# Four graph layers on eight cores: transfers on two queues, W2's column sums by TensorE, GAT and GCN in plain fp32, GCN's bias in PSUM, and unused products between TensorE's steps

## The chip, the cores and the metric

The kernel runs on the 8 cores of one Trainium2 chip, each with 8 of the 64 graphs and a copy of all weights; the cores exchange nothing. The metric is the device time in microseconds of the slowest core. The engines are TensorE (PE, with PEld for its weight loads), VectorE (DVE), ScalarE (ACT), GpSimd (POOL) and SyncE (SP), which issues DMAs.

## The reference

x is 64 graphs x 128 nodes x 256 features, adj is 64 x 128 x 128 with values from 0.05 to 1 or zero. All is fp32. Four layers follow one another; each is x = layernorm(x + L(x)):

```python
# L0, hypergraph: H = adj != 0, w = adj's first row; P(v) = Dinv * H (Binv * H^T v)
h = relu(P(x @ W1.T) + b1)
h = layer_norm(h) * gamma + beta
L0 = P(h @ W2.T) + b2 + x
# L1, GAT: e = leaky_relu(Wh a1 + (Wh a2)^T), masked where adj <= 0.5, softmax over axis 1
Wh = x @ W
L1 = elu(softmax(where(adj > 0.5, e, -9e15), axis=1) @ Wh)
# L2, GCN: A = max(adj != 0, I), d = rsqrt(row sums of A)
L2 = tanh((d * A * d) @ (x @ W) + b)
# L3, linear attention
q, k = split(x @ Wqk); v = x @ Wv
L3 = softmax(mask * sum(q * (adj @ (k * mask)), axis=features) / 16, axis=nodes) * v
```

## The kernel before

**Layout and order.** A core's 8 graphs are four groups (`:0` to `:3`) of two. Each engine has one list of steps with the group behind the colon: PE_ORDER, DVE_ORDER, ACT_ORDER, POOL_ORDER (lines 7 to 43), which `run` (line 1042) walks once, so every engine takes its steps strictly in the written order. All tiles live for the whole kernel; a step waits on semaphores (`s_...`) that count groups, and on `l_...` for loads. PSUM is 8 banks, two for each group (2g and 2g+1); banks 6 and 7 also serve the preparation of weights until group 3 needs them. SP issues all loads in one list (lines 256 to 272): adj, diag, b1, x, W1, gamma, beta, W2, b2, nodemask, GAT's weights, GCN's, layer 3's. At the end SP stores each group when its last norm is done.

**Products.** A product of features with weights is made from parts in reduced fp32 (`fp32r`): the operand's high part (a copy rounded to fp32r), and its low part (operand less high part), both of the features and of the weights, and three products hi*hi, hi*lo, lo*hi are added in PSUM (`split_product`, line 286). ScalarE writes the high part of what TensorE left in PSUM (`high_part`, line 785), DVE subtracts for the low part (`low_part`, line 592), and weights get theirs once: W1, W2, GAT, GCN and UV (layer 3). Products of plain fp32 tiles (adj, softmax, transposes) are single calls, and show as two records each in the trace.

**Start.** For each group `HT_of` (DVE) makes the 0/1 incidence and its column counts and Binv, `HTB_of` (POOL) scales it, `Dn_cols` (PE) makes the sums for D and the degrees, `D_inv` (DVE) the reciprocals, `deg_rsqrt` (POOL, a pow) d = deg^-0.5, `S_product` (PE) H B^-1 H^T, `S_of` (ACT) copies it, `D_rows` (PE) spreads Dinv along rows, and `PT_of` (DVE) makes P transposed. `warm` (line 298) is an unused product of 256 columns that keeps TensorE at work; there are 6. In POOL_ORDER `deg_rsqrt:0` stands before `HTB_of:0`.

**Layer 0.** px (PE) = X^T PT; its high and low part; h (PE, 24 products) with W1; r_of (ACT) the relu; r_high (ACT), r_low_front (DVE), r_low_back (POOL); y (PE, 24 products) with W2. The layer norm is folded in: gamma into W2 (`gamma_W2`, ACT), W2's columns made mean-free (`W2_sum` DVE, `W2_sums` PE, `W2_center` DVE), beta as a row `beta_w2` (`beta_W2` ACT, `beta_sum` POOL). The square's sums go by r_sq (ACT), sq_sum (POOL), ss (PE), h_mean2 (ACT), h_var (DVE) and h_rstd (POOL); y_of (DVE) scales, py (PE) applies P, v0 (DVE) adds the residual and takes the statistics, scale0 (POOL) makes rstd and -mean*rstd, and norm0 writes X, its first graph on DVE (line 629), its second on ACT (line 908). W2's path is W2_center, W2_high (ACT), W2_low (POOL, 1032 elements), y:0.

**Layer 1 (GAT).** x1T (PE, transposes), x1_high (ACT), x1_low (DVE), wh (PE, 12 split products with WGAT), wh_cols (ACT), wh1_rows (PE), score_of (ACT), leaky (DVE), e_exp (ACT), e_rec (DVE), wh_scaled (ACT), hp (PE), h_neg and h_exp (ACT) and v1 (DVE) for the elu, v1_sum (POOL), v1_stat (DVE), scale1, norm1.

**Layer 2 (GCN).** `ATd_of` (ACT) scales A by d along one side; nx (PE) = X^T ATd, nx_high, nx_low, agg (PE, 12 split products with WGCN), `agg_b` (DVE) scales by d and adds the bias, tanh (ACT), v2_sum (POOL), v2_stat (DVE), scale2, norm2.

**Layer 3.** x3T, x3_high, x3_low, z = adj X (PE), u and v (PE, 12 split products each), uz (DVE) the node's weight, wrow, w_max, p_exp, p_row, pcols, p_cols the softmax, v3 (DVE), scale3, norm3, and the store.

Of the kernel before, what the change touches and what calls it, by code (L numbers as in the profile page):

```python
# [7 lines left out]
    Dn_cols:0 warm:0 Dn_cols:1 warm:1 D_rows:0 S_product:0 S_product:1 warm:2 Dn_cols:2 D_rows:1 warm:3 px:0 px:1  # L8
    D_rows:2 S_product:2 warm:4 warm:5 h:0 px:2 W2_sums wa_product h:1 Dn_cols:3 qk_product y:0 ss:0 S_product:3
    D_rows:3 h:2 py:0 px:3 y:1 ss:1 h:3 py:1 x1T:0 y:2 ss:2 wh:0 wh1_rows:0 x1T:1 py:2 y:3 ss:3 wh:1 x1T:2 wh1_rows:1  # L10
    hp:0 py:3 wh:2 wh1_rows:2 hp:1 x1T:3 hp:2 nx:0 wh:3 agg:0 wh1_rows:3 nx:1 hp:3 agg:1 nx:2 x3T:0 z:0 agg:2 nx:3 u:0
    x3T:1 agg:3 z:1 wrow:0 u:1 v:0 x3T:2 wrow:1 z:2 pcols:0 u:2 x3T:3 v:1 pcols:1 z:3 u:3 wrow:2 v:2 wrow:3 pcols:2 v:3
# [5 lines left out]
    r_low_front:1 PT_of:3 v0:0 mask_of:3 px_low:3 r_low_front:2 h_var:1 y_of:1 norm0:0 v0:1 x1_low:0 norm0:1 h_var:2
    y_of:2 r_low_front:3 v0:2 leaky:0 x1_low:1 h_var:3 e_rec:0 norm0:2 y_of:3 x1_low:2 leaky:1 v1:0 e_rec:1 v0:3
    leaky:2 v1_stat:0 smask_cols norm0:3 e_rec:2 v1:1 norm1:0 x1_low:3 v1_stat:1 nx_low:0 v1:2 norm1:1 agg_b:0 leaky:3  # L20
    v1_stat:2 e_rec:3 v2_stat:0 nx_low:1 norm1:2 v1:3 agg_b:1 norm2:0 v1_stat:3 nx_low:2 x3_low:0 v2_stat:1 norm1:3
    agg_b:2 norm2:1 nx_low:3 uz:0 v2_stat:2 x3_low:1 agg_b:3 norm2:2 w_max:0 uz:1 v2_stat:3 p_row:0 x3_low:2 w_max:1
# [5 lines left out]
    GAT_high x2_of:1 r_sq:0 r_of:1 r_high:1 uv_raw x2_of:2 h_mean2:0 r_sq:1 ATd_of:0 S_of:3 r_of:2 r_high:2 px_high:3
    h_mean2:1 r_sq:2 GCN_high norm0:0 r_of:3 ATd_of:1 x1_high:0 adjTm_of:0 r_high:3 h_mean2:2 norm0:1 ATd_of:2
    wh_cols:0 r_sq:3 x1_high:1 x2_of:3 score_of:0 UV_high adjTm_of:1 e_exp:0 h_mean2:3 norm0:2 wh_scaled:0 wh_cols:1  # L30
    x1_high:2 score_of:1 h_neg:0 h_exp:0 e_exp:1 wh_cols:2 wh_scaled:1 score_of:2 e_exp:2 h_neg:1 h_exp:1 norm0:3
    wh_scaled:2 norm1:0 x1_high:3 nx_high:0 wh_cols:3 h_neg:2 h_exp:2 norm1:1 score_of:3 tanh:0 e_exp:3 nx_high:1
# [1061 lines left out]
```

## Time and profile before

| | us |
|---|---|
| median of 3 runs | 117.75 (117.59 to 118.93) |
| the profiled execution's own time | 117.83 |
| its span on the slowest core (7) | 115.8 |
| spans of the 8 cores | 111.9 to 115.8 |
| PE, DVE, ACT, POOL busy | 93.5, 71.0, 70.0, 69.8 |

The span runs from the first to the last instruction on one core; the device time has some 2 us more around it. Busy time of PE counts modelled ends of pipelined products, so a better measure of one record is the distance from its start to the next one's. "L292" is line 292 of the kernel, and a helper's line is shared by all that call it (L292 is every split product but y). Names that end in a letter and a digit lose the digit (W1's raw tile is `raw_w`, its high part `w_hi`). The granted clock is TensorE's, as a share of 2.4 GHz; its two levels are 1.0 and 0.5.

### The profile page before, as it was taken

The page shows a single profiled execution, that of the slowest core. Times are in us where ns is not written, and L with a number is a line of the kernel's source. Part 1 is how long each engine was busy: PE and PEld are TensorE (multiplying, and loading weights), DVE is VectorE, ACT ScalarE, POOL GpSimd, SP SyncE. Part 2 cuts the span into 40 slices and gives each one's busy share as a digit, 9 for nine tenths or more (in the row PEclk, how much of TensorE's full clock was granted, in tenths as well). Part 3 has the DMA queues.
Part 4 walks back from the last instruction along what each step waited for, and adds up shares of the span by engine and source line. Part 5 has one row for each costly group of instructions (what it writes and reads, how often), then busy time and mean ns, then how long its engine had stood idle before and what let it go on. Part 6 is the DMA issues. An engine that isn't in the chain of part 4 may idle for free.

```text
span 115.8 us, 2066 instructions; the slowest of 8 cores (111.9 to 115.8 us)
## 1 busy us (share of the span) xinstructions
PE 93.5 (81%) x636; PEld 85.5 (74%) x636; DVE 71.0 (61%) x251; ACT 70.0 (60%) x167; POOL 69.8 (60%) x120
## 2 busy tenths in 40 slices
PE   0069999999999999989997299929979999999100
PEld 0057997999999999978996179818859997998000
DVE  1064439881207745638676954784795989988850
ACT  4000518989977649869888862984875557541230
POOL 2006760659969969789688898475687354421440
PEclk9999999999999999999999958985999999999975
...
DMA packets 5339, 5.65 MB, mean 49 GB/s; under 512 B 1104, under 2 KB 4432, under 8 KB 5200
## 3 DMA queue, kind: packets, MB, share of 16 engines
...
q8 instruction: 5, 0.08, 0.3%
q14 instruction: 6, 0.05, 0.2%
HBM read 4.47 MB, written 1.05 MB: 48 GB/s over the span
## 4 chain that ended last, share of the span: by engine, by line
PE 28%; POOL 17%; issue 15%; DVE 12%; ACT 12%; POOLq 7%; DMA 5%; DVEq 1%
PE ps L292 8%; DMA adjT<-in_adj_t 5%; POOL rstd L1019 4%; POOLq L1005 4%; PE ps L445 3%; PE ps L300 3%; PE ps L391 3%; POOL r_lo L953 2%; POOL VY L1004 2%; PE ps L455 2%; DVE FT_lo L595 2%; ACT score L869 2%; POOL w_lo L948 2%; PE ps L337 2%; POOL VY L1006 2%
## 5 line engine op out<-in xcount | busy, mean ns | idle before, releaser
L788 ACT ACTIVATE FT_hi<-ps 128x512 fp32r<-128x512 f32 x16 | 9.4, 594 | 8.6 <-PE ps L414 3.0
L595 DVE TENSOR_TENSOR FT_lo<-ps,FT_hi 128x512 fp32r<-128x512 f32 x16 | 10.8, 679 | 5.2 <-ACT FT_hi L788 5.2
L619 DVE BATCH_NORM_STATS2 bn<-VY 128x6 f32<-128x256 f32 x32 | 12.0, 417 | 1.3 <-issue 0.4
L1019 POOL TENSOR_TENSOR rstd<-vare,neg_half 128x2 f32<-128x2 f32 x16 | 11.2, 702 | 2.3
L908 ACT ACTIVATE X<-VY,nmr,rstd 128x256 f32<-128x256 f32 x16 | 9.4, 594 | 4.5 <-POOL nmr L1022 4.4
L1017 POOL TENSOR_TENSOR vare<-mv,eps 128x2 f32<-128x2 f32 x16 | 3.4, 213 | 12.4 <-DVE mv L622 12.3
L292 PE MATMUL ps<-wuv_hi,FT_hi 128*128 128x256 f32 x32 | 9.7, 304 | 0.1
L292 PE MATMUL ps<-FT_hi,w_hi 128*128 128x256 f32 x32 | 9.3, 291 | 0.2 <-DVE w_lo L555 0.2
L391 PE MATMUL ps<-w_hi,r_hi 128*128 128x258 f32 x32 | 9.5, 295 | 0.0
L391 PE MATMUL ps<-w_lo,r_hi 128*128 128x258 f32 x32 | 9.1, 283 | 0.0
L391 PE MATMUL ps<-w_hi,r_lo 128*128 128x258 f32 x32 | 9.0, 282 | 0.0
L337 PEld LDWEIGHTS ps<-adjT,HT 128*128 128x128 f32 x16 | 3.7, 296 | 7.2 <-DVE HT L561 6.9
L292 PE MATMUL ps<-FT_lo,w_hi 128*128 128x256 f32 x32 | 9.0, 281 | 0.0
L292 PE MATMUL ps<-FT_hi,w_lo 128*128 128x256 f32 x32 | 9.0, 281 | 0.0
L292 PE MATMUL ps<-wuv_hi,FT_lo 128*128 128x256 f32 x32 | 9.0, 281 | 0.0
L292 PE MATMUL ps<-wuv_lo,FT_hi 128*128 128x256 f32 x32 | 9.0, 280 | 0.0
L337 PE MATMUL ps<-adjT,HT 128*128 128x2 f32 x16 | 3.2, 306 | 6.9 <-DVE HT L561 6.9
L445 PE MATMUL ps<-VY,score 128*128 128x256 f32 x16 | 6.2, 528 | 2.7 <-ACT VY L877 2.7
L982 POOL TENSOR_TENSOR dinv<-deg,neg_half 128x2 f32<-128x2 f32 x4 | 2.8, 698 | 8.8 <-DVE deg L574 8.8
L783 ACT ACTIVATE S<-ps 128x256 f32<-128x256 f32 x4 | 1.5, 376 | 10.7 <-PE ps L348 10.7
L629 DVE TENSOR_SCALAR X<-VY,mv,rstd 128x256 f32<-128x256 f32 x16 | 6.6, 415 | 2.3 <-POOL rstd L1019 2.2
L988 POOL TENSOR_TENSOR VY<-VY 128x512 f32<-128x512 f32 x4 | 5.2, 1296 | 4.0 <-DVE VY L684 4.0
...
## 6 DMA issues: line engine op xcount, KB each, us to landing
...
```

The source lines that it names most:

```text
L292: last = mm(dst, left(s, k), right(w, k), start=k == 0 and n == 0, stop=k == KD - 1 and n == len(PARTS) - 1)
L337: last = mm(ps[:, 2 * g + 1, G * N + 2 * q:G * N + 2 * q + 2], HT[:, g, q, :], adjT[:, g, q, 0:N + 1:N], start=True, stop=True)
L391: mm(ps[:, 2 * g + q, 0:D + 2], R[s][:, g, k, q, :], W2[w][:, k, :], start=k == 0 and n == 0, stop=k == KH - 1 and n == len(PARTS) - 1)
L445: last = mm(rows_of(g, 0)[:, q, :], score[:, g, q, :], Y[:, g, q, :], start=True, stop=True)
L595: T.tensor_tensor(FT[1][:, g, :, :, :], chunks_of(g, bank), FT[0][:, g, :, :, :].bitcast(fp32), ALU.subtract).then_inc(s_ftlo[layer], 1)
L619: T.bn_stats(bn6[:, layer, g, q, :], V[:, g, q, :])
L629: last = T.tensor_scalar(X[:, g, q, :], V[:, g, q, :], mv[:, layer, g, q, 0:1], rstd[:, layer, g, q:q + 1], ALU.subtract, ALU.mult)
L788: A(FT[0][:, g, :, :, :], chunks_of(g, bank), ACT.Copy).then_inc(s_fthi[layer], 1)
L908: A(X[:, g, G - 1, :], V[:, g, G - 1, :], ACT.Identity, scale=rstd[:, layer, g, G - 1:G], bias=nmr[:, layer, g, G - 1:G]).then_inc(s_xna[l ...
L988: P.tensor_tensor(V[:, g, :, :], V[:, g, :, :], Y[:, g, :, :], ALU.add).then_inc(s_v1, 1)
L1005: pool.drain()
L1019: P.tensor_tensor(rstd[:, layer, g, :], vare[:, layer, g, :], neg_half[:], ALU.pow).then_inc(s_rstd[layer], 1)
```

## The change

- **Transfers.** ScalarE's queue issues x, gamma, W2 and beta before ScalarE's first step. SP issues the first four graphs' adj (256 KB), then W1, diag, the other four graphs' adj, b1, and the rest. HT, the mask and adjTm wait for the half of adj that they read.
- **W2.** TensorE takes the sums over W2's rows itself, weighted with gamma/512 and beta: eight plain products of 256 columns whose stationary side is one column spread over 128. `gamma_W2`, `beta_W2`, `beta_sum` and `W2_sum` go; `W2_center` now multiplies by gamma and subtracts in four DVE steps.
- **GAT and GCN.** ScalarE copies the features once (`x1_copy`, `nx_copy`) and wh and agg are plain fp32 products with the raw weights; their high and low parts of features and weights go.
- **GCN's bias.** A product of two rows puts the bias into PSUM before agg adds to it, and tanh reads PSUM; `agg_b` goes. d now scales ATd from both sides: `d_rows` (PE) spreads d along rows, and `ATd_of` moves from ACT to DVE and multiplies with both. x1T waits for it.
- **Unused products.** 16 `spare` products of 256 columns (four for each group) go into the group's second bank, and there are 13 `warm` instead of 6, five of them before anything has landed.
- **Orders.** All four lists are new; HTB_of:0 stands first on GpSimd after `identity`.

```diff
 PE_ORDER = """
+    warm:0 warm:1 warm:2 warm:3 warm:4 Dn_cols:0 warm:5 warm:6 warm:7 Dn_cols:1 S_product:0 D_rows:0 warm:8 warm:9
+    S_product:1 px:0 warm:10 D_rows:1 Dn_cols:2 warm:11 S_product:2 warm:12 px:1 h:0 wa_product W2_sums h:1 D_rows:2
+    qk_product Dn_cols:3 px:2 y:0 ss:0 S_product:3 D_rows:3 h:2 px:3 py:0 spare0:0 y:1 ss:1 d_rows:0 h:3 py:1 y:2 x1T:0
+    ss:2 spare0:1 d_rows:1 wh:0 x1T:1 wh1_rows:0 py:2 y:3 ss:3 wh:1 spare0:2 wh1_rows:1 d_rows:2 py:3 hp:0 spare0:3
+    d_rows:3 x1T:2 hp:1 spare2:0 wh:2 spare1:0 wh1_rows:2 x1T:3 spare2:1 spare1:1 wh:3 hp:2 wh1_rows:3 nx:0 spare1:2
+    spare2:2 agg:0 hp:3 spare2:3 nx:1 spare1:3 spare3:0 agg:1 spare3:1 nx:2 x3T:0 z:0 agg:2 u:0 nx:3 spare3:2 x3T:1
+    agg:3 wrow:0 u:1 z:1 x3T:2 spare3:3 pcols:0 v:0 wrow:1 z:2 x3T:3 u:2 v:1 pcols:1 z:3 wrow:2 u:3 v:2 wrow:3 pcols:2
+    v:3 pcols:3
 DVE_ORDER = """
+    const HT_of:0 HT_of:1 loops D_inv:0 PT_of:0 D_inv:1 HT_of:2 px_low:0 PT_of:1 W1_low W2_cols HT_of:3 px_low:1
+    mask_of:0 D_inv:2 r_low_front:0 W2_center wa_cols PT_of:2 px_low:2 bias_rows D_inv:3 h_var:0 r_low_front:1 PT_of:3
...
 POOL_ORDER = """
+    identity HTB_of:0 AT_of:0 HTB_of:1 deg_rsqrt:0 HTB_of:2 AT_of:1 xb_of:0 AT_of:2 xb_of:1 r_low_back:0 HTB_of:3
+    xb_of:2 sq_sum:0 W2_low sq_sum:1 h_rstd:0 deg_rsqrt:1 xb_of:3 r_low_back:1 deg_rsqrt:2 r_low_back:2 sq_sum:2
...
-            sp.dma_start(flat_adj[:, :, 0:N], adj_t).then_inc(l_adj, 16)
+            sp.dma_start(flat_adj[:, 0:half, 0:N], adj_t[:, 0:half, :]).then_inc(l_adj[0], 16)
+            sp.dma_start(raw_w1[:], rows(w1_t)).then_inc(l_w1, 16)
             sp.dma_start(diag[:].rearrange("p g q -> p (g q)"), diag_t).then_inc(l_diag, 16)
+            sp.dma_start(flat_adj[:, half:NGRAPH, 0:N], adj_t[:, half:NGRAPH, :]).then_inc(l_adj[1], 16)
...
+            act.dma_start(X[:].rearrange("p g q d -> p (g q) d"), x).then_inc(l_x, 16)
+            act.dma_start(gamma_sb[:], gamma_cols).then_inc(l_w2, 16)
+            act.dma_start(raw_w2[:], w2_t.rearrange("(k p) n -> p k n", p=N)).then_inc(l_w2, 16)
+            act.dma_start(beta_sb[:], beta_cols).then_inc(l_w2, 16)
...
+            def plain_product(dst, left, right, added_to=None):
+                for k in range(KD):
+                    last = mm(dst, left(k), right(k), start=k == 0 and added_to is None,
+                              stop=k == KD - 1 and added_to in (None, G - 1))
+            def spare(g):
+                mm(ps[:, 2 * g + 1, 0:D], ones[:, 0:N], ones[:], start=True, stop=True)
             def W2_sums():
+                pe.wait_ge(s_wcols, 1)
+                pe.wait_ge(l_w2, 16 * 3)
+                for n, cols in enumerate((gamma_mean, beta_sb)):
+                    for k in range(KH):
+                        last = mm(ps[:, PREP_BANKS[0], n * D:(n + 1) * D], cols[:, k:k + 1].to_broadcast([N, N]), raw_w2[:, k, :],
+                                  start=k == 0, stop=k == KH - 1)
+            def d_rows(g):
+                pe.wait_ge(s_y, done(g))
+                pe.wait_ge(s_dinv, done(g))
+                for q in range(G):
+                    last = nc.tensor.transpose(squares_of(g, 1)[:, q, :], dinv[:, g, q:q + 1].to_broadcast([N, N]), ident[:])
             def agg(g):
+                pe.wait_ge(s_bias, 1)
+                mm(rows_of(g, 0), neg_ones[:], neg_bias[:].unsqueeze(1).to_broadcast([2, G, D]), start=True, stop=False)
+                pe.wait_ge(s_ft[2], done(g))
+                for q in range(G):
+                    last = plain_product(rows_of(g, 0)[:, q, :], lambda k: FTP[:, g, k, q, :], lambda k: raw_gcn[:, k, :], q)
...
             def W2_center():
+                for k in range(KH):
+                    last = T.scalar_tensor_tensor(raw_w2c[:, k, 0:D], raw_w2[:, k, :], gamma_sb[:, k:k + 1],
+                                                  ps[:, PREP_BANKS[0], 0:D], ALU.mult, ALU.subtract)
+                T.tensor_copy(beta_w2[:], ps[:, PREP_BANKS[0], D:2 * D]).then_inc(s_w2, 1)
+            def ATd_of(g):
+                dve.wait_ge(s_AT, done(g))
+                dve.wait_ge(s_drow, done(g))
+                for q in range(G):
+                    last = T.scalar_tensor_tensor(ATd[:, g, q, :], AT[:, g, q, :], dinv[:, g, q:q + 1], squares_of(g, 1)[:, q, :],
+                                                  ALU.mult, ALU.mult)
...
             def tanh(g):
-                act.wait_ge(s_aggb, done(g))
-                A(V[:, g, :, :], V[:, g, :, :], ACT.Tanh).then_inc(s_th, 1)
+                act.wait_ge(s_agg, done(g))
+                A(V[:, g, :, :], rows_of(g, 0), ACT.Tanh).then_inc(s_th, 1)
```

## Rows read from the trace of the kernel before

**Rows 1.** The cores: span and mean granted clock.
```profile
core 5: 111.9 us, clock 0.969
...
core 7: 115.8 us, clock 0.952
```

**Rows 2.** The page's 40 slices of the span: granted clock in tenths of full speed.
```profile
PEclk9999999999999999999999958985999999999975
```

**Rows 3.** Windows: length, then PE, PEld, DVE, ACT, POOL busy, PEclk, DMA share, GB/s.
```profile
2.90:20.30 17.40, 13.21 (x65) 11.57 (x66) 8.04 (x43) 4.81 (x11) 6.08 (x12) 1.00 0.91 254
...
18.00:57.00 39.00, 38.40 (x298) 36.70 (x298) 22.56 (x56) 32.15 (x75) 29.99 (x37) 1.00 0.05 15
57.00:66.00 9.00, 6.80 (x44) 5.65 (x42) 6.96 (x29) 7.81 (x25) 7.04 (x13) 1.00 0.00 0
66.00:82.00 16.00, 12.74 (x68) 11.16 (x69) 9.43 (x29) 10.14 (x25) 11.56 (x20) 0.79 0.00 1
82.00:107.00 25.00, 23.94 (x178) 21.75 (x177) 21.72 (x80) 14.22 (x36) 12.07 (x28) 1.00 0.02 8
```

**Rows 4.** Timeline of the start: start, length, engine, line, operation.
```profile
6.32 0.29 DVE L561 TENSOR_SCALAR_CACHE_REDUCE HT<-adjT 128x128 f32<-128x128 f32 x1 [5.00 <-DMA adjT<-in_adj_t]
...
8.14 0.15 DVE L550 TENSOR_SCALAR no_loop<-diag 128x8 f32<-128x8 f32 x1
...
9.31 0.14 DVE L572 TENSOR_SCALAR Dsafe<-ps 128x2 f32<-128x2 f32 x1
...
9.85 0.16 DVE L579 SCALAR_TENSOR_TENSOR Dinv<-ps,Drec 128x2 f32<-128x2 f32 x1
...
10.36 1.18 POOL L971 TENSOR_TENSOR HTB<-HT,Binv 128x256 f32<-128x256 f32 x2
...
18.15 1.22 DVE L555 TENSOR_TENSOR w_lo<-raw_w,w_hi 128x1024 fp32r<-128x1024 f32 x1
...
19.51 0.36 PE L292 MATMUL ps<-FT_hi,w_hi 128*128 128x256 f32 x1 [0.21 <-DVE w_lo L555]
```

**Rows 5.** Timeline of the end.
```profile
107.09 0.38 PE L505 MATMUL ps<-ident,prow 2*128 2x2 f32 x2
...
112.28 0.60 ACT L908 ACTIVATE X<-VY,nmr,rstd 128x256 f32<-128x256 f32 x1 [1.74 <-POOL nmr L1022]
```

**Rows 6.** Groups by shape: busy us, mean ns of one, idle before.
```profile
L595 DVE TENSOR_TENSOR FT_lo<-ps,FT_hi 128x512 fp32r<-128x512 f32 x16 | 10.8, 679 | 5.2 <-ACT FT_hi L788 5.2
L788 ACT ACTIVATE FT_hi<-ps 128x512 fp32r<-128x512 f32 x16 | 9.4, 594 | 8.6 <-PE ps L414 3.0 <-PE ps L455 2.8 <-PE ps L365 2.7
...
L695 DVE SCALAR_TENSOR_TENSOR VY<-ps,dinv,gcnb_row 128x256 f32<-128x256 f32 x8 | 3.5, 476 | 0.5 <-PE ps L292 0.5
...
L585 DVE TENSOR_TENSOR PT<-S,ps 128x256 f32<-128x256 f32 x4 | 1.7, 418 | 3.4 <-ACT S L783 2.3 <-PE ps L356 1.1
```

**Rows 7.** Timeline of TensorE: where steps of each kind begin.
```profile
22.43 1.06 PE L365 MATMUL ps<-PT,X 128*128 128x128 f32 x8
...
30.02 0.47 PE L391 MATMUL ps<-w_hi,r_hi 128*128 128x258 f32 x1
...
37.05 1.02 PE L405 MATMUL ps<-VY,PT 128*128 128x256 f32 x4
37.91 1.05 PE L365 MATMUL ps<-PT,X 128*128 128x128 f32 x8
38.72 0.37 PE L391 MATMUL ps<-w_hi,r_hi 128*128 128x258 f32 x1
```

**Rows 8.** Timeline of TensorE around its waits.
```profile
66.88 0.92 PE L414 MATMUL ps<-ident,X 128*128 128x128 f32 x4 [2.42 <-ACT X L908]
...
73.94 0.38 PE L436 MATMUL ps<-ident,wh 128*128 128x128 f32 x2
74.40 1.13 PE L455 MATMUL ps<-ATd,X 128*128 128x128 f32 x8
...
77.81 2.05 PE L445 MATMUL ps<-VY,score 128*128 128x256 f32 x4 [2.28 <-ACT VY L877]
```

More of the change, by code:

```diff
@@ L7 @@
 PE_ORDER = """
[L8 to L12, printed above, removed]
@@ L18 @@
[L18 to L22, printed above, removed]
@@ L28 @@
[L28 to L32, printed above, removed]
@@ L417, in x1T @@
             def x1T(g):
+                pe.wait_ge(s_ATd, done(g))
                 turn(1, g)
@@ L505, in pcols @@
                 mm(ps[:, 2 * g + 1, N:N + G], prow[:, g, :], ident[0:G, 0:G], start=True, stop=True).then_inc(s_pps, 1)
-            run((warm, W2_sums, wa_product, qk_product, Dn_cols, S_product, D_rows, px, h, y, ss, py, x1T, wh, wh1_rows, hp, nx, agg,
+            run((warm, spare0, spare1, spare2, spare3, W2_sums, wa_product, qk_product, Dn_cols, S_product, D_rows, px, h, y, ss, py, d_rows, x1T, wh, wh1_rows, hp, nx, agg,
                  x3T, z, u, v, wrow, pcols), PE_ORDER)
@@ L689, in v1_stat @@
                 norm_statistics(1, g)
-            def agg_b(g):
-                dve.wait_ge(s_agg, done(g))
-                for q in range(G):
-                    last = T.scalar_tensor_tensor(V[:, g, q, :], rows_of(g, 0)[:, q, :], dinv[:, g, q:q + 1], gcnb_row[:],
-                                                  ALU.mult, ALU.add)
-                last.then_inc(s_aggb, 1)
             def v2_stat(g):
@@ L733, in v3 @@
                 norm_statistics(3, g)
-            run((const, W2_sum, W2_center, wa_cols, smask_cols, loops, W1_low, HT_of, D_inv, PT_of, mask_of, px_low,
-                 r_low_front, x1_low, nx_low, x3_low, norm0, norm1, norm2, norm3, h_var, y_of, v0, leaky, e_rec, v1, v1_stat, agg_b, v2_stat, uz, w_max,
+            run((const, W2_cols, W2_center, wa_cols, bias_rows, smask_cols, loops, W1_low, HT_of, D_inv, PT_of, mask_of, ATd_of, px_low,
+                 r_low_front, x3_low, norm0, norm1, norm2, norm3, h_var, y_of, v0, leaky, e_rec, v1, v1_stat, v2_stat, uz, w_max,
                  p_row, v3), DVE_ORDER)
@@ L921, in norm3 @@
                 norm_apply(3, g)
[L923 to L924 removed]
+            run((W1_high, uv_raw, UV_high, S_of, px_high, x1_copy, nx_copy, x3_high,
+                 adjTm_of, x2_of, r_of, W2_high, r_high, r_sq, h_mean2, wh_cols, score_of,
                  e_exp, wh_scaled, h_neg, h_exp, tanh, z_of, p_exp, p_cols, norm0, norm1, norm2, norm3), ACT_ORDER)
```

184 lines of the change are left out of this document (74 added, 110 removed).

## The prediction

> **What bounds the kernel now.** I read the list of cores first, then the clock by slice, then a table of windows, and last the timeline of single engines. Everything below is argued on the slowest core, core 7: 115.8 us, where the quickest has 111.9 [rows 1]. The slices show a granted clock that falls in two places after the middle [rows 2]. The windows cut this into four parts. From 18 to 57 us TensorE has 38.4 of 39 us of work: it is the bound. From 57 to 66 it has 6.8 of 9. From 66 to 82 it has 12.7 of 16, at a mean granted clock of 0.79 of full speed, which means that some 42% of that stretch was at the lower level of 1.2 GHz. From 82 to 107 it has 23.9 of 25, nearly the bound again, and then nothing. The loads fill the first 20 us and cost nothing later (0.91 of the DMA engines there, 0.05 and less after) [rows 3]. So the span is: a start up to the first h at 19.5 us, TensorE's stretch of 87.6 us from there to the last pcols at 107.1, and a tail of 8.7 us (the last group's v3, its statistics, its norm and the store) [rows 4, 5]. Outside the span lie 2.0 us, as the profiled execution took 117.83 us; the median shown is 117.75, so a sum made against the profile stands within 0.1 us of it.
>
> **The start.** The first half of adj now is 256 KB alone on SP's queue, with W1 behind it and the second half behind that; x goes out at once from ScalarE's queue, with W2 behind it. Before, adj lands whole at 6.3 us. The first h comes 13.2 us after it, and much of this is order: the first HTB waits until 10.4 us, behind a pow that waits for D, and DVE only comes to W1's low part at 18.15 [rows 4]. I lay the new order on the same durations, counted from the landing of the first half. HT of groups 0 and 1 take 1.8 us (6.32 to 8.14), loops 0.25 with its drain, D_inv:0 0.7 (9.31 to 10.01), D_rows and the hand-overs to TensorE and back some 0.9, PT:0 0.42: 4.1. In that time HTB:0, S_product:0 and S_of:0 are done on the others, as HTB:0 is first on GpSimd now. Then DVE alone carries D_inv:1 0.7, HT:2 1.0, px_low:0 0.68, PT:1 0.42 and W1_low 1.22, 4.0 and with the gaps between them 4.3; px:0 on TensorE (0.85) and its high part on ScalarE (0.60) fit beside HT:2. That is 8.4 us from the landing to h:0, where there were 13.2 [rows 4, 6].
>
> Two landings can hold this up. The loads move 254 GB/s over their stretch from 2.9 to 20.3 us, and adj's 0.52 MB, 2.1 us at this rate from 2.9, landed at 6.3, 1.3 us after they would have been moved [rows 3, 4]. For x (1.05 MB) I get 9.4 us if only the first half of adj moves with it, and 12.5 us if SP's queue takes half of the rate. It is needed at px:0, which is 4.2 us after the half of adj, and from px:0 to h:0 there remain 4.1. For the half of adj I get 5.2 us alone and 6.3 when it shares with x evenly. So h:0 starts at 6.3 + 8.4 = 14.7 by the one chain, at 11.0 + 4.1 = 15.1 by the other; the ends are 13.6 (adj at 5.2, x at 9.4) and 16.6 (x at 12.5). The second half of adj stands before px_low:0 on DVE and is needed at about 11; it is moved in the same megabytes as x, so it can cost what x costs, and for both I add 0.2. I take 15.3, a gain of 4.2 us.
>
> The Trainium skill (DMA: Bandwidth & Descriptors, section "Issuing engines are not separate DMA queues") says that transfers of several issuing engines run on the same 16 DMA engines and interleave, so that a second issuer saves only issue time. It speaks against the change: by it x comes no sooner for being on another queue, and it takes rate from adj. A rival below works out from rows what that would cost.
>
> **TensorE's work from h:0 on.** By counting records and start-to-start times, the 87.6 us hold some 74 us of work. A 256-column record of the split products takes 0.12 us (24 of them fill 19.51 to 22.43), and h, y, wh, agg, u and v are 384 of these: 46. A plain fp32 product of 256 columns is two records of 0.215 (four in 37.05 to 37.91): py, hp, z, qk and W2's two sums are 60 records, 13. px, nx, the transposes and the small products come to 15 [rows 4, 7] (px's 8 records of 128 columns take 0.81). The other 13.6 us are waits and the low level: 2.4 and 2.3 us before x1T:3 and hp:3, an hp of four records that shows 2.05 us, where py, four records of the same size, shows 1.02 at the full level [rows 7, 8].
>
> What the change adds there:
> - W2's sums: eight plain products of 256 columns, 8 x 0.43 = 3.4, for two at 0.9. +2.6.
> - GAT's product in plain fp32: per group 4 products x 0.43 = 1.73 for 12 x 0.12 = 1.44. +0.3 x 4 = 1.2.
> - GCN's the same, and a bias product of 512 columns in reduced fp32, which I take as two records of 256 (0.24; the trace has none with two rows, but the columns set the time of all that it has). +0.54 x 4 = 2.1.
> - d_rows: two transposes each, between nothing, in a wait, and 0.46 by wh1_rows (73.94 to the next step at 74.40) [rows 8]; I take 0.27 for each. +1.1.
> - sixteen spare products of 0.43 each: 6.9.
>
> Together 13.9 us, so 87.9 us of work, as long as the whole stretch was before. The granted clock should then stay at the full level, because the low level came only behind the waits of over 2 us; the change puts work in the place of waiting, it doesn't make TensorE's row shorter. The spares cost nothing only where the next step's input would be late anyway; TensorE takes its steps in order, so each one that stands before a ready step costs 0.43.
>
> **What goes from the other engines** shortens the waits that are left. GAT's and GCN's low parts on DVE (8 x 0.68), agg_b (4 x 0.87), W2's gamma and beta products on ScalarE (eight steps of 256 columns), the weights' high and low parts and beta's sum on GpSimd (1.3 + 1.3 + 2.0) disappear; DVE gains ATd (8 records of 128 columns; the same kind of step on 256 takes 0.48, which bounds them from above, and half of it from below) and W2_center becomes four steps of 0.48, 1.9 us [rows 6]. On the path this counts once a layer: 0.68 in x1T to wh, 0.68 in nx to agg, 0.87 before tanh. I walked the new order with these durations. h:0 to y:0 is 2.9 + 0.8 + 3.4 + 2.9 + 0.2 + 1.6 + 0.4 + 0.85 = 13.1 us for 10.5 (19.51 to 30.02), so y:0 starts at 28.4; W2's own chain (sums done at 22.4, center 2.3 with the copy, high 1.1, low 2.4) gives 28.2, hidden just so; if it were late, each tenth goes to y:0. From y:0 to the end of the last ss there were 26.8 us, and there will be 27.6 with the dearer wh:0, two spares and two d_rows: 56.0, for 56.8 before: of the 4.2 us won 0.8 are left. Then norm0:3, which held x1T:3 until 66.9, is ready at about 65.0 and TensorE reaches it at 65.5. hp:3 can start near 74 for 77.8, since wh1_rows:3 comes 4 us sooner; nx:3, at 86.9 before, comes at about 85, with u:0 behind it already. From there the steps left are 18.3 us and the last pcols ends near 104.3.
>
> The sum: 15.3 + 87.9 + 1.2 (waits found in the walk, the largest 0.35 before py:3, and some slack at W2) + 8.7 = 113.1 us of span, and 2.0 outside of it: **115.1 us**, 2.3% below the median. Its own range is 113.3 to 117.2: h:0 at 14.7 without a wait, and at 16.6 with 2 us of them.
>
> **Rivals.**
> 1. *More is won.* The first half of adj is the early end (13.6 for h:0), and no wait is left: 13.6 + 87.9 + 8.7 + 2.0 = 112.2. For it: the quickest core ends 3.9 us before the slowest now [rows 1], so the slowest has something to lose. Against: all eight cores load at once, and the slowest of them counts.
> 2. *x starves adj.* If x's large pieces take the engines before adj's 512-byte ones, the half of adj lands when x does: 2.9 + 1.31/0.254 + 1.3 = 9.4, h:0 at 17.8, and the time is 117.6. This is the skill's rule at its worst, a packet of either queue in turn. Against: SP's issue still is as early as x's.
> 3. *The clock isn't held.* The waits go on, between spares, and the granted clock falls as before. The slow hp costs 1.0 and its neighbours as much: two times 1.2 to 1.5, together 2.7, and the time is 117.8.
> 4. *Slower.* TensorE becomes the bound with no gain to cover it. One mechanism: spares and dearer products stand in order in front of the steps that feed the softmax of groups 2 and 3 (wh1_rows, hp), so the waits behind them move later and aren't filled. Work is 87.9; with 6 us of waits left of the 13.6, the time is 15.3 + 87.9 + 6 + 8.7 + 2.0 = 119.9, and over 120.1 with anything more. It decides at the point where start and waits together pass 19.5 us (19.5 + 87.9 + 8.7 + 2.0 = 118.1): from 4.2 us of waits on nothing is won. For it: those waits come from the ScalarE and DVE chain from wh1_rows to hp, 3.9 us long, which the change only shortens by order [rows 8]. Against: that chain now has other groups' steps in front of it.
>
> **Chances.** Forecast 0.52, rival 1 0.18, rival 2 0.11, rival 3 0.08, rival 4 0.11. A measurement of this kernel tells about 2% from no change: under 115.4 is faster, over 120.1 slower. Of the forecast's case 0.31 lies under 115.4, with rival 1 0.49, and 0.02 from the milder forms of rivals 2 and 3: 0.51 faster. Most of rival 4 is under 120.1 only by little, half of it and a tail of 2 and 3 are 0.10 slower; 0.39 within. The range, 112.0 to 119.2, leaves about a tenth out at each side.
>
> **What the changed profile would show.** h:0 at 14 to 16.5 us, HTB:0 within 2 us of the first HT, x landed near 11. W2's sums as 16 records over 3.4 us, y:0 at about 28.5. TensorE with no idle of over 1 us from h:0 to 104, the clock at full level in every window of that stretch, records of wh and agg at 0.215. hp:3 near 74, nx:3 near 85, the tail of 8.7 unchanged. The forecast is wrong if h:0 starts after 17, if a wait of over 2 us stands before hp or nx in spite of the spares, or if the plain products take more than 0.215 a record.

## The result and the profile after

The changed kernel takes **124.66 us** (median, 124.45 to 125.3) where the kernel before takes 117.9 beside it. The ratio is 1.0584, 95% interval 1.0532 to 1.0635: slower by 5.8%. The forecast was 115.1. The profiled execution took 124.75 us with a span of 123.0, so 1.75 us lie outside of it. The chip has a slower state, into which the profiled executions of experiments 2, 8 and 15 fell: of these profiles only starts, landings and single waits are read, and experiment 15 has one run that counts.

The cores:

```profile
core 0: 123.0 us, clock 0.972
...
core 2: 120.0 us, clock 0.971
```

All eight cores are slower than the slowest core of before [rows 1], so this is no matter of one unlucky core. I read core 0 for the rest. The page's slices and queues:

```profile
PEclk9999999999999999999999999999999999999855
...
q1 hardware_dynamic: 4244, 3.82, 10.3%
q10 hardware_dynamic: 960, 1.58, 5.3%
```

Both dips of the granted clock in the middle [rows 2] are gone: that part of the change does what was forecast. q1 is SP's queue, q10 ScalarE's new one. The timelines of the start, first the two issues, then DVE and TensorE:

```profile
0.73 0.44 SPq L256 DMA_DIRECT2D adjT<-in_adj_t  x1
...
0.72 0.43 ACTq L781 DMA_DIRECT2D X<-in_x  x1
...
12.09 0.29 DVE L603 TENSOR_SCALAR_CACHE_REDUCE HT<-adjT 128x128 f32<-128x128 f32 x1 [10.76 <-DMA adjT<-in_adj_t]
...
14.72 0.17 DVE L592 TENSOR_SCALAR no_loop<-diag 128x8 f32<-128x8 f32 x1 [0.57 <-DMA diag<-in_diag_t]
...
18.25 0.42 DVE L627 TENSOR_TENSOR PT<-S,ps 128x256 f32<-128x256 f32 x1 [2.55 <-ACT S L802]
...
12.64 1.01 PE L360 MATMUL ps<-adjT,HT 128*128 128x2 f32 x4 [6.83 <-DVE HT L603]
13.51 2.91 PE L304 MATMUL ps<-ones 128*128 128x256 f32 x6
16.21 0.85 PE L360 MATMUL ps<-adjT,HT 128*128 128x2 f32 x4
16.93 0.79 PE L371 MATMUL ps<-HT,HTB 128*128 128x128 f32 x4
...
17.77 1.03 PE L304 MATMUL ps<-ones 128*128 128x256 f32 x4
...
23.20 0.36 PE L289 MATMUL ps<-FT_hi,w_hi 128*128 128x256 f32 x1
```

adj's first half and x are issued 10 ns apart. The half of adj is a quarter of x's bytes and yet is waited for until 12.09 us; before, the whole of adj had landed at 6.32 [rows 4]. The list of DMA issues has the landings (last column: median us from issue to landing):

```profile
X<-in_x ACTq DMA_DIRECT2D x1, 1024.0 KB, 7.5
...
adjT<-in_adj_t SPq DMA_DIRECT2D x2, 256.0 KB, 12.3
...
diag<-in_diag_t SPq DMA_DIRECT2D x1, 4.0 KB, 12.9
```

x, the four times larger load, lands at 0.72 + 7.5 = 8.2 us, the half of adj after it, and diag's 4 KB, issued at 1.78 us behind W1, at 14.7. Windows, in the columns of rows 3:

```profile
1.00:12.00 11.00, 4.63 (x10) 3.20 (x10) 0.33 (x7) 1.28 (x1) 0.29 (x1) 1.00 0.79 200
...
36.60:64.00 27.40, 27.40 (x216) 26.59 (x215) 15.67 (x49) 15.67 (x36) 22.17 (x32) 1.00 0.01 2
64.00:114.10 50.10, 49.97 (x298) 42.36 (x297) 34.13 (x128) 31.83 (x84) 25.05 (x55) 1.00 0.02 6
```

From h:0 on TensorE has no idle time left: 49.97 of 50.1 us, where it had 12.74 of 16 in the worst stretch before [rows 3]. And its list of waits holds two, both from the start:

```profile
PE ps L360 <- DVE HT L603: 6.8, 1, 6.8
PE ps L304 <- DVE ones L549: 1.2, 1, 1.2
```

The later steps of TensorE (L414 is y, L421 ss, L477 hp):

```profile
26.97 1.97 PE L328 MATMUL ps<-raw_w,gamma_mean 128*128 128x256 f32 x8
...
30.32 0.47 PE L289 MATMUL ps<-FT_hi,w_hi 128*128 128x256 f32 x1
...
36.58 0.37 PE L414 MATMUL ps<-w_hi,r_hi 128*128 128x258 f32 x1
...
63.54 0.50 PE L421 MATMUL ps<-mean_row,VY 128*128 128x1 f32 x4
...
82.20 1.03 PE L477 MATMUL ps<-VY,score 128*128 128x256 f32 x4
...
85.34 0.49 PE L494 MATMUL ps<-neg_bias,neg_ones 2*128 2x512 f32 x1
85.77 1.99 PE L296 MATMUL ps<-raw_gcn,r 128*128 128x256 f32 x8
87.60 0.59 PE L308 MATMUL ps<-ones 128*128 128x256 f32 x2
...
114.09 0.38 PE L538 MATMUL ps<-ident,score 2*128 2x2 f32 x2
```

So the span of the slowest core is 23.2 + 90.9 + 8.9 = 123.0 where it was 19.5 + 87.6 + 8.7 = 115.8 [rows 4, 5]: 3.7 us are lost at the start, 3.3 in TensorE's stretch, 0.2 in the tail.

### The profile page after: what moved, and what is told of

Its sections match the earlier page's. It is cut to its first block, busy times and chain, and to the rows that moved or that the text cites. A ratio compares the mean times of both kernels' runs of the same rounds, so it can differ in the third digit from the quotient of the medians.

```text
span 123.0 us, 2119 instructions; the slowest of 8 cores (120.0 to 123.0 us)
## 1 busy us (share of the span) xinstructions
PE 106.3 (86%) x674; PEld 94.9 (77%) x674; DVE 67.2 (55%) x248; ACT 63.5 (52%) x149; POOL 64.8 (53%) x116
## 4 chain that ended last, share of the span: by engine, by line
PE 70%; issue 11%; DMA 9%; POOL 4%; POOLq 2%; ACT 1%; DVE 0%; DVEq 0%
PE ps L296 12%; PE ps L289 11%; PE ps L414 9%; DMA adjT<-in_adj_t 9%; PE ps L308 5%; PE ps L304 4%; PE ps L477 3%; PE ps L388 3%; PE ps L487 3%; PE ps L328 3%; PE ps L428 3%; POOL rstd L1017 3%; PE ps L445 2%; PE ps L360 2%; PE ps L371 2%
## 5 line engine op out<-in xcount | busy, mean ns | idle before, releaser
L1015 POOL TENSOR_TENSOR vare<-mv,eps 128x2 f32<-128x2 f32 x16 | 3.8, 240 | 19.5 <-DVE mv L667 19.5
L304 PE MATMUL ps<-ones 128*128 128x256 f32 x26 | 10.4, 551 | 1.2 <-DVE ones L549 1.2
L969 POOL TENSOR_TENSOR HTB<-HT,Binv 128x256 f32<-128x256 f32 x4 | 2.5, 614 | 16.1 <-DVE Binv L609 16.1
L414 PE MATMUL ps<-w_hi,r_hi 128*128 128x258 f32 x32 | 9.7, 303 | 0.0
L360 PEld LDWEIGHTS ps<-adjT,HT 128*128 128x128 f32 x16 | 3.2, 260 | 7.8 <-DVE HT L603 7.5
L308 PE MATMUL ps<-ones 128*128 128x256 f32 x32 | 9.1, 382 | 0.0
L414 PE MATMUL ps<-w_lo,r_hi 128*128 128x258 f32 x32 | 9.0, 282 | 0.0
L414 PE MATMUL ps<-w_hi,r_lo 128*128 128x258 f32 x32 | 9.0, 282 | 0.0
L845 ACT ACTIVATE r<-ps,b_sb 128x256 f32<-128x256 f32 x16 | 6.6, 469 | 4.4 <-PE ps L289 4.4
L646 DVE TENSOR_TENSOR FT_lo<-ps,FT_hi 128x512 fp32r<-128x512 f32 x8 | 5.5, 687 | 5.5 <-ACT FT_hi L807 5.4
## 6 DMA issues: line engine op xcount, KB each, us to landing
raw_w<-in_w_t SPq DMA_DIRECT2D x1, 512.0 KB, 13.1
raw_w<-in_w_t ACTq DMA_DIRECT2D x1, 512.0 KB, 11.7
```

The lines of the kernel that those rows point to most:

```text
L304: mm(ps[:, PREP_BANKS[0], 0:D], ones[:, 0:N], ones[:], start=True, stop=True)
L308: mm(ps[:, 2 * g + 1, 0:D], ones[:, 0:N], ones[:], start=True, stop=True)
L360: last = mm(ps[:, 2 * g + 1, G * N + 2 * q:G * N + 2 * q + 2], HT[:, g, q, :], adjT[:, g, q, 0:N + 1:N], start=True, stop=True)
L414: mm(ps[:, 2 * g + q, 0:D + 2], R[s][:, g, k, q, :], W2[w][:, k, :], start=k == 0 and n == 0, stop=k == KH - 1 and n == len(PARTS) - 1)
L646: T.tensor_tensor(FT[1][:, g, :, :, :], chunks_of(g, bank), FT[0][:, g, :, :, :].bitcast(fp32), ALU.subtract).then_inc(s_ftlo[layer], 1)
L845: A(r[:, g, m, :, :].rearrange("p q n -> p (q n)"), ps[:, 2 * g + 1 - m // 2, m % 2 * G * N:(m % 2 + 1) * G * N], ACT.Relu, bias=b1_sb[:, ...
```

## The experiments

Ratios are to the kernel before, run on the same chip beside each.

**1. The transfers alone.** The kernel before, with the changed kernel's two lists of loads and its wait by halves of adj.

```diff
-            sp.dma_start(flat_adj[:, :, 0:N], adj_t).then_inc(l_adj, 16)
+            sp.dma_start(flat_adj[:, 0:half, 0:N], adj_t[:, 0:half, :]).then_inc(l_adj[0], 16)
...
-            sp.dma_start(flat_x, x).then_inc(l_x, 16)
+            act.dma_start(X[:].rearrange("p g q d -> p (g q) d"), x).then_inc(l_x, 16)
```

> The kernel before with the transfers of the change alone: x, gamma, W2 and beta from ScalarE's queue, adj in two halves with W1 between them. Theory S (the first half of adj is starved by x and W2, and this is what made the change slower): the first HT comes at 9 to 12 us instead of 5 to 6.3, and the time is 121 to 124. Rival W (TensorE's added work of 14 us made it slower, the start hardly counts): 117 to 119.

Measured: 126.03 us (125.84 to 126.65), ratio 1.0666 (1.06 to 1.0733). Its timelines on the slowest core:

```profile
11.44 0.29 DVE L558 TENSOR_SCALAR_CACHE_REDUCE HT<-adjT 128x128 f32<-128x128 f32 x1 [10.12 <-DMA adjT<-in_adj_t]
...
17.09 0.29 DVE L558 TENSOR_SCALAR_CACHE_REDUCE HT<-adjT 128x128 f32<-128x128 f32 x1 [2.58 <-DMA adjT<-in_adj_t]
...
28.06 0.35 PE L289 MATMUL ps<-FT_hi,w_hi 128*128 128x256 f32 x1 [0.21 <-DVE w_lo L552]
```

The transfers alone cost 8 us, more than the whole change, and the time lies above the 121 to 124 expected. From h:0 to the end this kernel needs 124.2 - 28.1 = 96.1 us, as before (96.3), so all of it is lost at the start: 5.1 us in adj's landing and 3.4 between it and h:0. The 3.4 are waits for other loads of SP's queue: 0.99 us for diag and 2.58 for the second half of adj, which the old order on DVE needs before D_inv:0. The kernel before has neither wait.

**2. The change on one queue.** All loads on SP, adj's halves first, the rest in the old order; ScalarE issues none.

```diff
-            act.dma_start(X[:].rearrange("p g q d -> p (g q) d"), x).then_inc(l_x, 16)
...
+            sp.dma_start(X[:].rearrange("p g q d -> p (g q) d"), x).then_inc(l_x, 16)
```

> The changed kernel with all loads on SP's queue in the old order, adj's two halves first and one behind the other. Theory S: the first HT at 5 to 6, h:0 at 15 to 17 instead of 23.2, the time 117 to 119. Rival W: 122 to 125, as TensorE has the same work from h:0 on.

Measured: 121.31 us (119.49 to 122.48), ratio 1.0193 (1.002 to 1.0366). The half of adj is there at 3.6 to 5.7 us instead of 8.8 to 12.1, and h:0 starts at 15.0 to 18.5 instead of 19.8 to 23.2. This is the start that was forecast (15.3), and it came from one queue, not from two. The time lies between the two expectations, and its interval is too wide to say how much of the loss is left. One reason is that y:0 starts at 28.4 to 33.4, as on some cores wa_product waits for GAT's weights (1.1 us on the slowest).

**3. No spares.** The changed kernel without its 16 unused products.

```diff
-    h:2 px:3 py:0 spare0:0 y:1 ss:1 d_rows:0 ...
+    ... h:2 px:3 py:0 y:1 ss:1 d_rows:0 ...
```

> The changed kernel without its 16 spare products, transfers as changed. They are 6.9 us of TensorE's work. Theory S with TensorE as the bound from h:0 on: 119 to 121, that is 3.5 to 5.5 us less, since the granted clock may fall where they stood. If the spares only fill waits, as they are meant to, 124 to 126 with the clock falling after the middle.

Measured: 122.71 us (122.37 to 123.95), ratio 1.0388 (1.0337 to 1.044), 1.95 us less than with them, between the two expectations. A window of its slowest core and its list of waits:

```profile
66.00:82.00 16.00, 13.80 (x70) 10.52 (x68) 10.03 (x42) 13.44 (x39) 7.55 (x15) 1.00 0.00 1
```
```profile
PE ps L296 <- ACT r L812: 1.3, 3, 0.7
...
PE ps L477 <- ACT VY L889: 0.8, 2, 0.6
```

Of the spares' 6.9 us some 2 stood in front of ready steps; the others filled waits, or moved them. But the clock stays at the full level without them too: no wait behind h:0 is over 0.7 us now, where there were 2.4 and 2.3 [rows 8]. So the spares bought nothing. What took away the longer waits is not shown: it can be the shorter chains on the other engines, or TensorE's dearer products in front of these steps.

**4. Both.** One queue and no spares.

> Both edits: all loads on SP's queue in the old order, and no spare products. If the two costs are independent, the savings add: 113 to 115, and this beats both kernels. Rival W gives about 118 to 120.

Measured: 118.63 us over ten runs (117.39 to 120.39), ratio 1.0009 (0.9967 to 1.0052): no difference from before, and not the 113 to 115 expected. The two savings did add up, 0.039 and 0.020 of the ratio for 0.058 together; each was smaller than I had thought. TensorE's timeline on the slowest core:

```profile
11.27 1.13 PE L392 MATMUL ps<-PT,X 128*128 128x128 f32 x8 [1.52 <-DMA X<-in_x]
...
20.04 1.05 PE L341 MATMUL ps<-a_sb,raw_gat_t 128*128 128x2 f32 x8 [1.32 <-DMA raw_gat<-in_gat_w]
20.96 2.46 PE L332 MATMUL ps<-raw_w,gamma_mean 128*128 128x256 f32 x8
```

px:0 now waits for x, and wa_product for GAT's weights, which SP issues late in the old order. W2's sums behind that wait take 5.0 us (20.96 to 25.99) for 3.35 above, and the window over their second half has a granted clock of 0.55:

```profile
23.00:26.00 3.00, 3.00 (x10) 2.36 (x9) 0.00 (x0) 0.00 (x0) 3.00 (x4) 0.55 0.00 0
```

**5. x in small pieces.** x in 8 transfers of 128 KB, which read 1 KB rows, on ScalarE's queue.

```diff
-            act.dma_start(X[:].rearrange("p g q d -> p (g q) d"), x).then_inc(l_x, 16)
+            for piece in range(NGRAPH):
+                act.dma_start(X[:, piece // G, piece % G, :], x[:, piece, :]).then_inc(l_x, 16)
```

> The changed kernel, but x goes out from ScalarE's queue as eight transfers of 128 KB, whose rows are 1 KB, instead of one with rows of 8 KB. The bytes and the queues are the same. Theory D (the two queues take turns by piece, so x's 8 KB pieces leave adj's 512-byte pieces a sixteenth of the engines): adj's first half lands at 6 to 7.5 us instead of 9 to 12, and the time falls by 2 to 4. Theory B (the queues share by bytes or by something else than the piece): adj lands as late as before, and the time stays within 1 us, or grows with the seven issues more.

Measured: 127.65 us (125.75 to 128.45), ratio 1.0828 (1.0774 to 1.0882). The first HT starts at 4.2 to 8.7 us over the cores (mean 7.0, for 9.6 in the changed kernel), as expected, but x itself is late, px:0 starts at 15.9 to 19.9, and the time goes up by 3 us instead of falling by 2 to 4. The edit changes two things, though. ScalarE's issues on the slowest core:

```profile
0.72 7.46 ACTq L782 DMA_DIRECT2D X<-in_x  x8
```

The eight issues take 7.3 to 8.4 us over the cores, for 0.43 of the one. So x now goes out a piece at a time, and that alone can be why adj's half comes sooner and x later. Whether the size of x's rows matters is not shown by this run.

**6. x behind adj's half.** ScalarE's queue issues x when adj's first half has landed.

```diff
+            act.wait_ge(l_adj[0], 16)
             act.dma_start(X[:].rearrange("p g q d -> p (g q) d"), x).then_inc(l_x, 16)
```

> The changed kernel, but ScalarE's queue waits for the landing of adj's first half before it issues x. Theory S: the first HT comes at 4 to 5 us, x lands near 4 + 7.5 = 12, px:0 starts there and h:0 at 16 to 17, for 20 to 23: the time is 119 to 121. If something else than x holds adj back (W1 behind it on its own queue), the first HT stays at 8 or later.

Measured: 127.21 us (125.41 to 128.61), ratio 1.0666 (1.059 to 1.0742). TensorE's timeline of the slowest core, and its DMA issues:

```profile
19.43 2.04 PE L388 MATMUL ps<-PT,X 128*128 128x128 f32 x8 [6.20 <-DMA X<-in_x]
```
```profile
X<-in_x ACTq DMA_DIRECT2D x1, 1024.0 KB, 12.7
```

The half of adj is early again (3.9 to 7.1), and now x, with SP's other loads already under way beside it, needs 12.7 us for what took 7.5. One of the two loads on which the start hangs is late in either way, and the time misses its expectation by more than 4 us.

**7. The halves alone.** The kernel before with adj in two transfers on SP, nothing else.

```diff
-            sp.dma_start(flat_adj[:, :, 0:N], adj_t).then_inc(l_adj, 16)
+            sp.dma_start(flat_adj[:, 0:half, 0:N], adj_t[:, 0:half, :]).then_inc(l_adj[0], 16)
+            sp.dma_start(flat_adj[:, half:NGRAPH, 0:N], adj_t[:, half:NGRAPH, :]).then_inc(l_adj[1], 16)
```

> The kernel before with one edit: adj as two transfers of 256 KB, one behind the other ahead of all else on SP's queue, and HT, mask and adjTm wait for the half that they read. The first HT should come at 3.6 to 5.6 us instead of 4.9 to 6.3. If the start is bound by adj, 116.5 to 117.5; if px waits for x (landed near 11.4) or h for W1's chain, as the old order has it at 19.5, within 0.5 us of 118.1.

Measured: 118.12 us (116.95 to 125.15), ratio 0.9966 (0.9919 to 1.0013). The first HT moves to 4.0 to 4.8 us, h:0 only to 16.4 to 18.1 (16.5 to 19.5 before): x and the old order hold it.

**8. One queue, no spares, and wa_product later.** Kernel 4 with wa_product moved behind h:1.

```diff
-    ... px:1 h:0 wa_product W2_sums h:1 D_rows:2
+    ... px:1 h:0 W2_sums h:1 wa_product D_rows:2
```

> The changed kernel with all loads on SP's queue, no spare products, and wa_product (which waits for GAT's weights, landed near 20 us) moved behind h:1. In the same kernel without this move, y:0 began at 29.6 to 32.3 us on the eight cores, with a wait of 1.3 us before wa_product and the low clock level behind it. I expect y:0 at 28 to 30 and 115.5 to 117.5 us, 1 to 3 below 118.6. If the late y:0 comes from W2's landing, nothing is gained.

Measured: **116.87 us** over ten runs (115.84 to 118.45), ratio 0.9857 (0.9822 to 0.9893). It is 1.4% faster than the kernel before, less than the 2% that the prediction asks for but with an interval that lies below 1, and 6.9% faster than the changed one (0.9857 / 1.0584 = 0.931). The move of wa_product is 1.5% of this (0.9857 / 1.0009). No other complete kernel of this study was faster.

**9. No warms.** The changed kernel without warms 5 to 12.

```diff
-    warm:0 warm:1 warm:2 warm:3 warm:4 Dn_cols:0 warm:5 warm:6 warm:7 Dn_cols:1 S_product:0 D_rows:0 warm:8 warm:9
+    warm:0 warm:1 warm:2 warm:3 warm:4 Dn_cols:0 Dn_cols:1 S_product:0 D_rows:0
```

> The changed kernel without the eight warm products that stand between the steps of the start (5 to 12; the five ahead of the first landing stay). Theory: three of them (0.9 us each at the low level) stand before Dn_cols:1 and S_product:0 on the path from the first HT to h:0, so this path is 8.4 to 9.0 us instead of 11.1 to 11.7 and the time about 122.2, 2.5 us under the changed kernel's 124.7. Rival: the warms lie beside DVE's steps, or without them TensorE stays at the low level up to h:0; then the path keeps 11 us, and the time is within 1 us of 124.7.

Measured: 123.75 us (123.53 to 124.5), ratio 1.049 (1.0444 to 1.0536). The path from the first HT to h:0 is 10.0 to 12.8 us, 11.0 on the mean for 11.4 with them. By the numbers this is the rival, but neither reason holds as it stands: the warms are in front of PT:0 (S_product:0 starts at 16.93 above, behind 2.7 us of them), but taking them away shows another hold at nearly the same place, diag: DVE waits for it on all eight cores, for 0.5 to 2.8 us.

**10. One queue, no bias product.** Kernel 8 without agg's product of two rows; it leaves out GCN's bias.

```diff
-                mm(rows_of(g, 0), neg_ones[:], neg_bias[:].unsqueeze(1).to_broadcast([2, G, D]), start=True, stop=False)
```

> The one-queue kernel without spares and with wa_product behind h:1 (116.9 us), with agg's bias product left out, so GCN's bias is not added. Theory: the bias product costs 0.43 us of TensorE's time for each group instead of the 0.24 of the forecast, and the agg behind it 1.92 instead of 1.73, so agg's step falls by 0.62 us, and with four groups on a TensorE that is the bound the time is 114.4 to 115.0. Rival: the bias product runs while agg waits for the features, so it costs nothing on the path: 116.3 to 116.9.

Measured: 115.42 us (114.24 to 116.52), ratio 0.97 (0.9645 to 0.9755): 1.6% or 1.85 us under kernel 8 by the two ratios, of the 2.5 (4 x 0.62) that the first expectation has. Its list of waits, and that of kernel 8:

```profile
PE ps L300 <- ACT r L809: 2.1, 3, 0.7
```
```profile
PE ps L300 <- ACT r L811: 1.3, 3, 0.7
```

Some 0.8 us of the four bias products lie in the wait for nx_copy and so cost nothing; the others are on the path.

**11. x first.** Kernel 8 with x ahead of adj's second half, and HT:2 behind PT:1 on DVE.

```diff
-     ... PT_of:0 D_inv:1 HT_of:2 px_low:0 PT_of:1 W1_low ...
+     ... PT_of:0 D_inv:1 px_low:0 PT_of:1 HT_of:2 W1_low ...
```

> The one-queue kernel without spares (116.9 us) with x loaded ahead of adj's second half, and HT of group 2 moved behind px_low:0 and PT:1 on DVE. Theory: one queue moves its loads in the order of their issue, so x lands 1 us earlier than behind the whole of adj (262 KB at some 250 GB/s), px:0 starts 1 us earlier (10.8 to 12.8), h:0 too, and the time is about 116.0. Rival: h:0 is held by W1 and DVE's steps, not by x: px:0 moves, h:0 does not, and the time stays at 116.9 or goes up by the late HT:2.

Measured: 119.76 us (118.58 to 120.21), ratio 1.0126 (1.0058 to 1.0194): 3 us worse, the rival's case. TensorE's timeline on core 0:

```profile
10.44 1.13 PE L392 MATMUL ps<-PT,X 128*128 128x128 f32 x8 [0.41 <-DMA X<-in_x]
...
13.72 0.61 PE L364 MATMUL ps<-adjT,HT 128*128 128x2 f32 x4 [1.50 <-DVE HT L607]
...
15.81 1.03 PE L375 MATMUL ps<-HT,HTB 128*128 128x128 f32 x4 [0.94 <-POOL HTB L968]
...
17.48 1.92 PE L392 MATMUL ps<-PT,X 128*128 128x128 f32 x8
19.05 0.56 PE L293 MATMUL ps<-FT_hi,w_hi 128*128 128x256 f32 x1
```

px:0 did move up, from 11.7 to 10.1 us on the mean of the cores. But TensorE's list has Dn_cols:2 and S_product:2 ahead of px:1 and h:0, so the HT:2 that I had moved back holds h:0 itself, at 19.1.

**12. W2 alone on the second queue.** Kernel 8 with gamma, W2 and beta issued by ScalarE.

```diff
-            sp.dma_start(raw_w2[:], rows(w2_t)).then_inc(l_w2, 16)
+            act.dma_start(raw_w2[:], w2_t.rearrange("(k p) n -> p k n", p=N)).then_inc(l_w2, 16)
```

> The one-queue kernel without spares (116.9 us) with gamma, W2 and beta alone issued at once on ScalarE's queue; x, adj, W1 and the rest stay on SP's in the same order. Theory: any load of large rows that runs on a second queue beside the half of adj takes the DMA engines from it; W2 is 512 KB in 1 KB rows, half of x and in smaller pieces, so HT:0 moves from 3.6 to 5.5 to some 5 to 7, x from about 11.9 to 13 to 14, and the time is 118 to 119. Rival: only x's 8 KB rows (or x being late itself) do the harm: HT:0 and x stay where they are within 0.5 us, and the time is 116.5 to 117.2.

Measured: 119.49 us (118.92 to 120.77), ratio 1.0103 (1.0041 to 1.0165). DMA issues on its slowest core:

```profile
X<-in_x SPq DMA_DIRECT2D x1, 1024.0 KB, 12.9
...
raw_w<-in_w_t ACTq DMA_DIRECT2D x1, 512.0 KB, 6.2
```

HT:0 stays at 3.7 to 4.6 us, against the theory: W2's 1 KB rows do not delay the half of adj. They delay what SP's queue holds behind it. x lands 9.2 to 12.9 us after its issue over the cores (7.5 to 9.3 in kernel 8), and diag's 4 KB 6.2 to 9.6 us (3.2 to 4.8). DVE on the slowest core:

```profile
11.44 0.17 DVE L593 TENSOR_SCALAR no_loop<-diag 128x8 f32<-128x8 f32 x1 [5.54 <-DMA diag<-in_diag_t]
...
13.09 0.42 DVE L628 TENSOR_TENSOR PT<-S,ps 128x256 f32<-128x256 f32 x1 [0.68 <-PE ps L380]
```

DVE waits for diag on all eight cores, 1.3 to 5.5 us, where kernel 8 has this wait on one core (0.86). On the slowest core diag, with two warms and S_product:1 behind it, is the hold: px:0 waits only 0.27 us for x there, and on three others not at all. h:0 is 1.9 us later on the mean of the cores; the ratios differ by 2.9 us, and the last 1.0 I did not follow. So the second queue lets pass a load that is needed later, even where it leaves the half of adj alone.

**13 and 14. diag first, with the warms and without.**

```diff
+            sp.dma_start(diag[:].rearrange("p g q -> p (g q)"), diag_t).then_inc(l_diag, 16)
             sp.dma_start(flat_adj[:, 0:half, 0:N], adj_t[:, 0:half, :]).then_inc(l_adj[0], 16)
```

> The changed kernel with diag's 4 KB issued ahead of adj's first half instead of behind W1. In the changed kernel DVE waits 0.5 to 2.2 us for diag on every core, and PT:0 stands 6.0 to 6.8 us behind the first HT. Theory of two holds: the warms ahead of S_product:0 end at the same time as diag's wait, so without the wait for diag only the wait for S gets longer; first HT to h:0 goes from 11.4 to 10.9 to 11.3 on the mean, and the time falls by 0.5 at most and may rise by the 0.5 us of the issue: 124.2 to 125.2. Rival: diag alone held PT:0; the path is then 9.3 to 10 us and the time about 123.0.

> The same and without warms 5 to 12. Theory of two holds: both being gone, PT:0 stands 4.1 to 4.6 us behind the first HT and h:0 another 4.9 to 5.5, so the path is 9.0 to 10.0 us instead of 11.4, and the time about 122.8, 1.9 under the changed kernel. Rival: without the warms TensorE is at the low level up to h:0 and its steps (px 1.9 us instead of 1.06) take what the order gives back: the path stays over 10.5, and the time at 123.7 or above.

Measured: 125.69 us (125.14 to 125.8), ratio 1.0588 (1.0473 to 1.0703) with the warms, and 123.03 us (122.21 to 123.32), ratio 1.0377 (1.0296 to 1.0458) without. DVE's timeline at PT:0, of the one and of the other (slowest core of each):

```profile
18.51 0.42 DVE L627 TENSOR_TENSOR PT<-S,ps 128x256 f32<-128x256 f32 x1 [3.59 <-PE ps L379]
```
```profile
15.38 0.42 DVE L627 TENSOR_TENSOR PT<-S,ps 128x256 f32<-128x256 f32 x1 [1.08 <-PE ps L379]
```

With diag early, DVE waits 3.59 us for TensorE, that stands in the warms; with the warms gone too, 1.08. The path from the first HT to h:0 is 11.9 us on the mean with diag alone (0.6 above what I expected), 11.0 without the warms alone, 9.3 without both, for 11.4. Two holds that end together cover each other: to take away one gives 0.4 us or nothing, to take away both 2.1. As all eight warms go out together, the trace alone says that it is 5 to 7, those in front of S_product:0, that count.

**15. Kernel 8 without warms 5 to 12.**

> The one-queue kernel without spares (116.9 us) without warms 5 to 12 as well. Its px:0 waits for x at 11.7 to 12.4, so the warms before it are in TensorE's waiting time. Theory: they cost nothing there and hold the granted clock; without them px and the first half of h run at the low level, h:0 comes 0.5 to 1.5 us later and the time is 117.3 to 118.4. Rival: they stand in front of ready steps here too, and the time is 116.0 to 116.6.

Measured: 116.89 us in one run, kernel 8's own time (116.87), with h:0 at 16.1 to 17.0 where kernel 8 has 14.6 to 19.3. That is neither of the two, and one run is too little to tell 0.5 us.

## Why the prediction was wrong

Against the forecast, core 0 is 7.9 us late at h:0 (23.2 for 15.3) and 1.8 us longer from there to the last pcols (90.9 for 87.9 + 1.2); the tail is 0.2 longer, and 0.25 less lies outside the span. That is 9.65, the 124.75 of the profiled execution less 115.1.

**The step that failed is adj's landing.** The prediction put the first half at 5.2 us alone and 6.3 when it shares with x evenly, and in rival 2 at 9.4 at the worst, with a chance of 0.11. It landed at 8.8 to 12.1. So rival 2 had the mechanism and the forecast's own sum did not, and even rival 2 put h:0 at 17.8 for the 23.2 measured. Two things were wrong in the step. I took sharing to be even; and my worst case let the half land when x does, which is no worst case, since it landed after x (8.2): by 12 us the window shows 200 GB/s x 11 us = 2.2 MB moved, 0.9 more than x and the half of adj together, so parts of later loads went in front of it. Experiment 1 shows the price of the transfers in the old order of steps (+8 us, 5.1 of them this landing). Experiment 2 gives the landing back whole and 4.7 us of h:0 on the mean of the cores, and 3.9% of the time. Experiments 6 and 12 show that it is not this one pairing: with a load on the second queue beside them, x came late in the one, and diag and x in the other.

The Trainium skill (DMA: Bandwidth & Descriptors, section "Queues, rings and completion order") says that each DMA engine takes turns between the rings it has work for, one packet at a time. The trace agrees in so far as the queue with the large pieces had its 1 MB at 8.2 us and the other its 256 KB at 12.1, and the 1 KB rows of experiment 12 left the half of adj alone. That the size of the pieces sets the shares is an inference; no run here changes it alone. The same page's rule that stood in the prediction, that a second issuer saves only issue time, does not fit x, and the measurement decides. x was issued 1.8 us sooner than before and landed 3.2 us sooner, at 8.2 for 11.4 (2.55 + 8.9 in the kernel before), where the prediction had it near 11. Half of adj came 5.8 us later than the whole of it before.

**From the landing to h:0** I had 8.4 us; it was 11.0 to 11.8. Experiments 9, 13 and 14 settle 2.1 us of it: they are two holds that I hadn't priced, diag's 4 KB issued behind W1, and the warms, of which 5 to 7 stand in front of S_product:0. I had followed x and adj through the new lists of loads, but not diag. And the 13 warms weren't in the sum at all: they count at their real length, which is twice the usual here, behind 6.8 us in which TensorE stood idle: six records in 2.7 us (13.51 to 16.21), where the next four take 0.87. Without both holds 9.3 us are left, 0.9 over my walk.

**h:0 to y:0** took 13.4 us for 13.1 forecast, W2's sums 3.35 for 3.4, y:0 to the end of the last ss 27.5 for 27.6. **The clock** was held, as forecast, and rival 3 is out; but the reason was only half right: it is held without the spares as well (experiment 3). hp:3 started at 82.2 for 74, and all but 0.3 of the difference is the late start.

**The bias product** is the other miss: I took 512 columns as two records of 256, 0.24 us; it is one record of 0.43 (85.34 to 85.77), and the eight of agg behind it take 1.83 for 1.73, so agg's step is 2.26 for 1.97. Over four groups this is up to 1.2 of the 1.8 us by which the stretch is longer (experiment 10 has 1.85 for leaving it out altogether, with 0.8 more hidden in waits); the other 0.6 lies in my count of TensorE's old work, and I can't say where.

**Rival 4**, the slower one, had the right balance: it says that nothing is won from the point where start and waits pass 19.5 us. The start alone was 23.2. But its mechanism, waits behind the spares, didn't occur: there is no wait on TensorE after h:0. **The spares** stood in the sum with all of their 6.9 us; a kernel without them is 1.95 faster, so the other 4.9 took the place of waiting, as the prediction had it. What they were to buy, the clock, was there without them.

What the change's other parts are worth is seen in experiments 4 and 8. Fewer steps on ScalarE, DVE and GpSimd, adj by halves and HTB:0 early, with TensorE busier than before, come to nothing in experiment 4, and to 1.4% with wa_product behind h:1. No run parts them.
